# A latent attention recut into 16 units of 18 steps, with an f32 weighted sum and the neighbouring work between the steps

**Profile.** How to read it: one execution, slowest core, us unless ns; L and a number is a source line. 1 busy time by engine, 2 the same in 40 slices (tenths; PEclk the granted TensorE clock), 3 DMA queues, 4 the chain that set the end, 5 groups by cost and what they waited for, 6 DMA issues and landing times.

```text
span 2915.8 us, 36900 instructions
## 1 busy us (share of the span) xinstructions
PE 2560.2 (88%) x12388; PEld 1984.6 (68%) x12388; DVE 1615.5 (55%) x3256; ACT 1429.9 (49%) x2464; POOL 691.0 (24%) x524
## 2 busy tenths in 40 slices
PE   4797896896974655888799999999999999999999
PEld 3565565665653244566488888888888888888887
DVE  5745646546549966666466555445444444444444
ACT  3474574574654622343366544444444444444443
POOL 4773773854840041543100000000000000000000
PEclk9698697897896976899899999999999999999999
DMA  2000000000010000000200000000000000000000
GB/s 85 1 1 2 1 1 2 1 1 2 1 31 0 0 16 3 1 2 2 58 12 12 9 14 12 12 15 12 12 11 15 12 12 12 15 11 4 8 22 30
DMA packets 44196, 34.30 MB, mean 12 GB/s; under 512 B 18608, under 2 KB 39524, under 8 KB 43876
## 3 DMA queue, kind: packets, MB, share of 16 engines
q1 hardware_dynamic: 44004, 31.87, 3.9%
HBM read 27.33 MB, written 4.19 MB: 11 GB/s over the span
## 4 chain that ended last, share of the span: by engine, by line
PE 50%; DMA 0%; DVE 0%; ACT 0%; SPq 0%; issue 0%; DVEq 0%
PE psum L1920 24%; PE psum L1933 17%; PE psum L1935 8%; DMA rawe<-in_L_ffn_W_dram 0%; PE psum L1897 0%; PE psum L825 0%; SPq L1651 0%; DVE X L1768 0%; PE psum L1905 0%; DVE X L1774 0%; DVE WS L1693 0%; ACT L1859 0%; ACT WS L1827 0%; ACT hF L1859 0%; ACT hS_hi L1862 0%
## 5 line engine op out<-in xcount | busy, mean ns | idle before, releaser
L1933 PE MATMUL psum<-WS,hS_hi 128*128 128x512 f32 x2048 | 748.6, 399 | 0.2 <-DVE X L1774 0.2
L1744 DVE TENSOR_TENSOR hS_lo<-hF,hS_hi 128x512 fp32r<-128x512 f32 x512 | 348.7, 690 | 657.4 <-ACT hS_hi L1862 656.1
L1859 ACT ACTIVATE hF<-psum,b 128x512 f32<-128x512 f32 x512 | 353.2, 690 | 723.8 <-PE psum L1920 723.7
L1920 PE MATMUL psum<-zT_hi,WS 128*128 128x512 f32 x2048 | 643.5, 395 | 2.5 <-DVE zT_lo L1705 2.5
L1935 PE MATMUL psum<-WS,hS_lo 128*128 128x256 f32 x2048 | 573.1, 280 | 0.0
L1933 PEld LDWEIGHTS psum<-WS,hS_hi 128*128 128x128 f32 x2048 | 384.3, 188 | 100.1 <-DVE X L1774 10.4
L1935 PEld LDWEIGHTS psum<-WS,hS_lo 128*128 128x128 f32 x2048 | 386.1, 189 | 21.3
L1920 PEld LDWEIGHTS psum<-zT_hi,WS 128*128 128x128 f32 x2048 | 349.4, 188 | 70.2 <-issue 2.9
L1862 ACT ACTIVATE hS_hi<-psum,b 128x512 fp32r<-128x512 f32 x512 | 349.1, 682 | 0.0
L1920 PE MATMUL psum<-zT_lo,WS 128*128 128x512 f32 x1024 | 319.8, 393 | 0.0
L1920 PEld LDWEIGHTS psum<-zT_lo,WS 128*128 128x128 f32 x1024 | 192.8, 188 | 46.0
(11 more groups left out here) (326 smaller groups left out, 3929.3 us busy)
## 6 DMA issues: line engine op xcount, KB each, us to landing
rawe<-in_L_ffn_W_dram SPq DMA_DIRECT2D x64, 256.0 KB, 2.7
X<-in_x_dram SPq DMA_DIRECT2D x4, 1024.0 KB, 11.0
out_dram<-X SPq DMA_DIRECT2D x8, 512.0 KB, 2.9
b<-in_L_ffn_b_dram SPq DMA_DIRECT2D x1, 1024.0 KB, 7.5
H<-in_L_ffn_w_down_dram SPq DMA_DIRECT2D x1, 704.0 KB, 7.5
H<-in_L_ffn_w_gate_dram SPq DMA_DIRECT2D x1, 640.0 KB, 4.7
H<-in_L_ffn_w_up_dram SPq DMA_DIRECT2D x1, 640.0 KB, 5.9
rWl<-in_L_xattn_Wlkv_dram SPq DMA_DIRECT2D x1, 512.0 KB
```

Source lines behind the costliest of these rows:

```text
L1744: dve.tensor_tensor(hS["lo"][:, m % NH, :], hF[:, m % 2, :], f32(hS["hi"][:, m % NH, :]), ALU.subtract).then_inc(s["hs"], 1)
L1859: act.activation(hF[:, m % 2, :], bank[4 + m % 2][:], ACT.Gelu_apprx_tanh, bias=bias)
L1920: i = pe.matmul(bank[4 + m % 2][:], w1(x, e % 2, kk, f), zT[y][:, kk, c * CH:(c + 1) * CH], start=j == 0, stop=j == 5)
L1933: pe.matmul(bank[t].rearrange("p (x d) -> p x d", x=2), hS["hi"][:, m % NH, t * P:(t + 1) * P], w2_both(e % 2, f), start=f == 0, stop=False)
```

**Old kernel.**

- median of three runs: 2925.5 us
- the profiled execution: 2917.56 us, span 2915.8 us, mean granted clock 0.922
- latent attention in the span: about 47 to 862 us
- TensorE, weight loads: busy 2560.2 us (88%), 1984.6 us (68%)
- VectorE: 1615.5 us (55%)
- ScalarE: 1429.9 us (49%)
- GpSimd: 691.0 us (24%)

**Computes.**

```python
xn = layernorm(ctx) * g + b                      # (4, 77, 192)
ln = layernorm(layernorm(x)) * g + b             # (4, 1024, 256)
q  = ln @ Wq.T
kv = concatenate([xn @ Wkv.T, ln @ Wlkv.T], axis=1)   # 77 + 1024 keys
q, k, v = split_heads(...)                       # 4 heads of 64
qn = rmsnorm(q, qn_g) * 64 ** -0.5
kn = rmsnorm(k, kn_g)
attn = softmax(where(mask, qn @ kn.T, -max))     # (4, 4, 1024, 1101)
x = x + (attn @ v) @ Wo.T + bo
```

**Modification.** The weighted sum uses f32 weights and f32 values in one matmul. The loop over batches is unrolled and runs over 16 units (batch, head) of 18 steps. In the steps of a unit the next unit's heads are turned (steps 1 to 5), its context scores and coarse maxima are made (steps 6 to 16), two tile pairs of the next batch are projected in the first two units of a batch and one in the third (from steps 7 and 12), and one pair of output tiles of the batch before is projected (steps 15 to 17). K, Q and V have two buffers. Keys and queries are turned before they are scaled by gamma and split, and the shift rows reach the tile QB by DMA. The diff, cut to its core:

```diff
+    V = sb("V", [P, 2, NK, H0, E0 + 2])
+    PR = sb("PR", [P, 4, CH])
+    TURNS = {1: 0, 2: 1, 3: 2, 4: 3, 5: 4}
+    COARSE = {7: 0, 8: 1, 9: 2, 11: 3, 12: 4, 13: 5, 15: 6, 16: 7}
+    def pair_at(u, st):
+        b, h = divmod(u, H0)
+        p = 2 * h + (0 if st == 7 else 1)
+        return (b + 1) * NP + p if b + 1 < B and st in (7, 12) and p < NP else None
...
         @block.sync
+                    for t in range(TC):
+                        o = (half * TC + t) * P
+                        sp.dma_start(f32(QB[E0:E0 + 1, v % 2, o:o + P]), f32(RW[t:t + 1, n % 2, :])).then_inc(s["rd"], 16)
...
         @block.gpsimd
-                pool.wait_ge(s["kept"], (b + 1) * N1)
-                pool.wait_ge(s["GF"], (b + 1) * N1)
-                    ... (VL, VH from V)
-                for m in range(NB):
-                    if low_made(0, m)[0] == "pl":
-                        low_part(pool, b, m)
...
         @block.vector
+            def low_turned(v, c):
+                dve.wait_ge(s["th"], 5 * v + c + 1)
+                src = bank[(6, 7)[c % 2]]
+                if c < 3:
+                    o, w = (KOFF + c * CH, CH) if c < 2 else (0, C)
+                    dve.scalar_tensor_tensor(KA[E0:, v % 2, o:o + w], src[0:E0, 0:w], k.gam[0:E0, 1:2],
+                                             f32(KA[0:E0, v % 2, o:o + w]), ALU.mult, ALU.subtract).then_inc(s["tl"], 1)
+            def coarse_max(v, t):
+                dve.wait_ge(s["cs"], TB * v + t + 1)
+                dve.tensor_reduce(mc[:, t:t + 1], k.psum[:, 0:2, :], AX.XY, ALU.max).then_inc(s["cd"], 1)
...
         @block.scalar
-                        act.activation(PR[0:r, m % 2, :], bank[4 + m % 2][0:r, :], ACT.Exp, **bias)
-                        act.activation(PH[0:r, m % 4, :], bank[4 + m % 2][0:r, :], ACT.Exp, **bias).then_inc(s["ex"], 1)
+            def high_turned(v, c):
+                act.wait_ge(s["tc"], 5 * v + c + 1)
+                    act.activation(KA[0:E0, v % 2, o:o + w], src[0:E0, 0:w], ACT.Identity, scale=k.gam[0:E0, 1:2])
+                    act.activation(KB[0:E0, v % 2, o:o + w], src[0:E0, 0:w], ACT.Identity, scale=k.gam[0:E0, 1:2])\
+                        .then_inc(s["th"], 1)
+            def weights(m):
+                act.wait_ge(s["sc"], m + 1)
+                if m >= 4:
+                    act.wait_ge(s["av"], m - 3)
+                act.activation(PR[0:r, m % 4, :], bank[4 + m % 2][0:r, :], ACT.Exp, **bias).then_inc(s["ex"], 1)
...
         @block.tensor
-                    for i, (v, w) in enumerate(((VH, high), (VL, high), (VH, low))):
-                        mm = pe.matmul(bank[6][0:E0 + 1, :], v[0:r, kt, h, 0:E0 + 1], w,
-                                       start=kt == 0 and i == 0, stop=kt == NK - 1 and i == 2)
+                pe.matmul(bank[2 + q][0:E0 + 1, :], V[0:r, b % 2, kt, h, 0:E0 + 1], PR[0:r, m % 4, :],
+                          start=kt == 0, stop=kt == NK - 1).then_inc(s["av"], 1)
+            def coarse(v, t):
+                pe.wait_ge(s["tl"], 5 * v + 5)
+                if n:
+                    pe.wait_ge(s["cd"], n)
+                for c in range(2):
+                    i = pe.matmul(bank[c][:], QA[:, v % 2, t * P:(t + 1) * P], KA[:, v % 2, KOFF + c * CH:KOFF + (c + 1) * CH],
+                                  start=True, stop=True)
+                i.then_inc(s["cs"], 1)
+            for m in range(NM + LAG):
+                u, st = divmod(m, NS)
+                v = u + 1
+                if m < NM:
+                    scores(m)
+                if m >= LAG:
+                    weigh(m - LAG)
+                if st == 0:
+                    turn_row(u, 1)
+                if st == 4 and u:
+                    turn_sums(2 * u - 1)
+                if st == 13:
+                    turn_sums(2 * u)
+                if v < NU:
+                    if st in TURNS:
+                        turn_heads(v, TURNS[st])
+                    if st in (6, 8):
+                        context_scores(v, st // 2 - 3)
+                    if st in COARSE:
+                        coarse(v, COARSE[st])
+                    if st == 13:
+                        turn_row(v, 0)
+                for a in (7, 12):
+                    pr = pair_at(u, a)
+                    if pr is not None:
+                        if st == a:
+                            turn_z(pr)
+                        ts = tiles_of(pr)
+                        if st == a + 2:
+                            project_qk(ts[0])
+                        if st == a + 3:
+                            project_v(pr)
+                        if st == a + 4 and len(ts) == 2:
+                            project_qk(ts[1])
+                r = out_pair_at(u)
+                if r is not None:
+                    if st == 15:
+                        turn_out(r)
+                    if st == 17:
+                        project_out(r)
```

More of the change, by code:

```diff
@@ L331, in latent_attention @@
[L331 to L345, removed]
@@ L353, in latent_attention @@
-    names = ("z turned lnF split proj kept sq rnr rn G GF stacked kturned qturned kst qst "
-             "mm mneg bturned bst sc ex pl plv vs av ou oturned on o2turned otf osplit yo xadd dve pool bo init").split()
-    s = {n: k.sem(f"a_{n}") for n in names}
[L356 to L359, removed]
+    lnF = sb("lnF", [P, KD, 2, P])
+    lnS = {x: sb(f"ln_{x}", [P, KD, 2, P], F32R) for x in ("hi", "lo")}
+    QK = sb("QK", [P, 2, TB, 2 * H0, E0])
+    KX = sb("KX", [P, 2, H0, E0])
@@ new lines, in latent_attention @@
+    V = sb("V", [P, 2, NK, H0, E0 + 2])
+    SQ = sb("SQ", [P, 2, 2 * H0, E0])
+    ss = sb("ss", [P, 2 * NK, 2 * H0])
+    rn = sb("rn", [P, 2 * NK, 2 * H0])
+    QA = sb("QA", [P, 2, S], F32R)
+    QB = sb("QB", [P, 2, S], F32R)
+    KA = sb("KA", [P, 2, NKEY], F32R)
+    KB = sb("KB", [P, 2, NKEY], F32R)
+    mxc = sb("mxc", [P, TC, C])
+    m0 = sb("m0", [P, TB])
+    mc = sb("mc", [P, TB])
+    MN = sb("MN", [P, TB])
+    RW = sb("RW", [TC, 2, P], F32R)
+    PR = sb("PR", [P, 4, CH])
+    OU = sb("OU", [P, CH])
@@ L360, in latent_attention @@
+    rden = sb("rden", [P, TC])
+    O = sb("O", [P, 2, TB, D])
+    OS = {x: sb(f"OS_{x}", [P, 2, KD, P], F32R) for x in ("hi", "lo")}
+    names = ("z zt lnf ls pj pv qk vk ssr rn qn tc th tl cc cm cs cd mn rt rk rd sc ex av ou ot on o2 oh ol yo xa bo "
+             "dve init").split()
+    s = {n: k.sem(f"a_{n}") for n in names}
+    NQ = S // CH
+    NS = NQ * NK
+    NU = B * H0
+    NM = NU * NS
+    NP = (NK + 1) // 2
     LAG = 3
+    CTX = TB
+    ROW = 16 * TC
+    TURNS = {1: 0, 2: 1, 3: 2, 4: 3, 5: 4}
@@ L384, in coarse_banks, with pairs_by, tiles_by, tiles_of @@
-    def coarse_banks(h, t):
-        return 4 if h == 0 and t % 2 else 0
-    with nc.Block() as block:
+    def pair_at(u, st):
+        b, h = divmod(u, H0)
+        p = 2 * h + (0 if st == 7 else 1)
+        return (b + 1) * NP + p if b + 1 < B and st in (7, 12) and p < NP else None
+    def pairs_by(u):
+        b, h = divmod(u, H0)
+        return min(B * NP, (b + 1) * NP + min(2 * h, NP))
+    def tiles_by(u):
+        n = pairs_by(u)
+        return n // NP * NK + 2 * (n % NP)
+    def tiles_of(pr):
+        b, p = divmod(pr, NP)
+        return [b * NK + j for j in range(2 * p, min(2 * p + 2, NK))]
@@ L437, in _, with add_bias @@
+            def add_bias(b):
+                pool.wait_ge(s["z"], (b + 1) * NP)
+                for t in range(0, TB, 2):
+                    xt = k.X[:, b * TB + t:b * TB + t + 2, :]
+                    pool.tensor_tensor(xt, xt, k.bo0[:].unsqueeze(1).broadcast_to([P, 2, D]), ALU.add)\
+                        .then_inc(s["bo"], 1)
+            for b in range(B):
+                for j in range(NK):
+                    inverse_norm(b * NK + j)
+                add_bias(b)
         @block.vector
@@ new lines, in split_ln @@
+            def split_ln(pr):
+                dve.wait_ge(s["lnf"], pr + 1)
+                if pr >= 1:
+                    dve.wait_ge(s["pj"], tiles_of(pr)[0])
+                    dve.wait_ge(s["pv"], pr)
+                if len(tiles_of(pr)) == 2:
+                    parts = [(slice(0, P), slice(0, KD), slice(0, 2), slice(0, P))]
+                else:
+                    parts = [(slice(0, P), 0, 0, slice(0, C)), (slice(0, DC1), 1, 0, slice(0, C))]
+                for x in parts:
+                    link(dve.tensor_copy(lnS["hi"][x], lnF[x]))
+                    i = dve.tensor_tensor(lnS["lo"][x], lnF[x], f32(lnS["hi"][x]), ALU.subtract)
+                i.then_inc(s["ls"], 1)
@@ new lines, in split_out, with add_out @@
+            def split_out(r):
+                dve.wait_ge(s["oh"], r + 1)
+                dve.tensor_tensor(OS["lo"][:].rearrange("p t k q -> p (t k q)"), bank[out_pair_bank(r)][:],
+                                  f32(OS["hi"][:]).rearrange("p t k q -> p (t k q)"), ALU.subtract).then_inc(s["ol"], 1)
+            def add_out(r):
+                dve.wait_ge(s["yo"], r + 1)
```

(291 more changed lines are left out.)

602 lines of the change are left out of this document (213 added, 389 removed).

**Forecast.** The prediction took TensorE to bound the loops and short chains over all engines the stretches between. Units 552 us, start 62 and end 14 gave 628 in place of 815, 187 less, rounded to 180: 2745 us, range 2695 to 2815.

**After the run.** The edit saved 3.7% of the run time.

The changed kernel takes 2815.5 us (median of four runs, 2806.93 to 2816.27) against 2923.1 us before: the ratio is 0.9626 with a 95% interval of 0.9598 to 0.9654, so 108 us less. The profiled execution took 2816.15 us, with a span of 2814.4 us. The time lies at the upper end of the stated range, 2815 us, and the gain is 108 us where 180 were forecast.

What follows compares the result with a forecast made beforehand.

Steps and rivals of the forecast that it cites:

- That the loops are bound by TensorE and the stretches between by chains over several engines: Attention before the change: 72-step loops of 102 us, TensorE busy 97.7; between them, short chains over all engines.
- The stretch around a loop: Time in each batch outside its dense loop: some 83 us, TensorE busy for 56 us at a granted clock of 0.65.
- That the f32 matmul costs 0.455 us and frees 68 us: Weighted sum of each step: one f32 matmul at 0.455 us replaces three fp32r at 0.69, freeing 68 us over 288 steps.
- The waits between the queues: In the units, in-order queues make engines wait: 42 us with two pairs to project, 30 for the others, 552 in all.
- the allowance of 56 us for waits: Over the 16 units: the part of the forecast 552 us above TensorE's own work of 31 us a unit.
- The work before the first unit: First batch's projections, turns and maxima ahead of the loop: about 62 us.
- The turn of a coarse score and its maximum: Coarse scores have one pair of banks, so each waits for the last maximum: about 2 us a turn.
- The other side: Slower case: waits between steps keep TensorE at the 0.65 clock, 48 us a unit, 2955 us; chance of slower 0.03.
- The end of the attention: What remains of the attention after the loop of units: about 14 us.
- the forecast's own sum: Total for the changed stretch: 628 us in place of 815, 187 less, before rounding the gain down to 180.

**Why the gain came out at 108 us and not at 180.**

The main cause of the gain is the recut: the work that stood between the loops now fills the steps of one dense loop. Against it stands a weighted sum that became dearer on TensorE, which is the main reason why the gain fell short. With the f32 sum put alone into the kernel before, the time rose by 41 us, to 2965.4; 27 of them arose in the loops, and some 13 outside them, beside a VectorE cast that took 6.30 us in place of 0.85. From 2965.4, with the same sum, the changed kernel takes off 150 us, to 2815.5. Without those 13 the recut is worth some 135 us and the f32 sum costs 27. In the loop of units (one batch and head each, 18 steps) TensorE is busy for 592.6 of 618 us at a granted clock of 0.99. Before, some 100 us lay between two loops, and over the first such stretch TensorE was busy for 72.5 of 102.5 us at 0.65:

```profile
233.50:336.00 102.50, 72.52 (x310) 56.62 (x309) 67.38 (x137) 39.24 (x88) 47.12 (x35) 0.65 0.00 1
```

Point by point:

- **That the loops are bound by TensorE and the stretches between by chains over several engines.** Right in the main. With the turns and coarse maxima of each batch's first head made apart, the kernel took 66 us more, and in that piece a coarse score and its maximum took turns at 2.6 us. With the projections apart it took 33 us more. The stretch around a loop was put at 83 us and was some 100 (above); no term of the sum used it. The loops are not TensorE's alone: of the 49 us of work that the dearer sum adds, 27 showed in the time of the old loops.
- **That the f32 matmul costs 0.455 us and frees 68 us.** This is the step that failed. The four f32 records of the context attention, 1.82 us, were read as four matmuls and were two: that line has 96 matmuls in the program and 192 records in the trace. The changed kernel's step shows 0.86 us for one f32 matmul against 0.69 for three fp32r ones, 49 us more of TensorE work over 288 steps and not 68 less. With three fp32r matmuls for the sum in the new order, and no second exp and no subtraction, the kernel took 2780.5 us, 35 less. "FP8 and Floating Point Precision" of the Trainium skill, section "TensorE Precision Notes", has true FP32 as four passes through the array. By that, an estimate is 4 x 0.23 = 0.92 us; the trace has 0.86, and shows two records and no passes.
- **The waits between the queues.** The forecast took 42 us for a unit with two pairs of tiles to project and 30 for any other; the means were 44.7 and 35.4. So the units took 622 us and not 552. The price of the f32 sum alone would have added 288 x 0.405 = 117 us (from 0.455 to 0.86). The sum came out only 70 too low because its other terms, the allowance of 56 us for waits (552 less 16 x 31) above all, were 47 us too high. That the time came in at the edge of the range is therefore partly luck: two errors stood against each other. An allowance was not wrong in kind. With one fp32r matmul for the sum TensorE had 181 us less to do, and the time fell by 86 only.
- **The work before the first unit.** 62 us were forecast; it took about 70 (48 to 118 us of the span). The turn of a coarse score and its maximum was put at 2 us and took 2.6 at a granted clock of 0.50.
- **The other side.** The forecast named 2955 us in case the clock stayed at 0.65. It did not; the loop had 0.99.

The end of the attention, forecast at 14 us, took 14 us. Units too long by 70 us and the start by 8 make up 78 of the 79 us between the forecast's own sum (187 less) and the result.

**What to carry to other kernels.**

Count the instructions of a line in the program before dividing its time by the count in the trace: an f32 matmul leaves two records. In the old loops, which kept TensorE busy, one f32 matmul (0.86 us for 512 columns) in place of three fp32r ones (0.69 us) spared the other engines and cost 27 us. Whether the exact sum of three fp32r matmuls, with its second exp and its subtraction, would fit between the steps of the new order was not run: the kernel with three fp32r matmuls there, 35 us faster, leaves both out and is less exact. Short chains over several engines are worth more between the steps of a dense loop than alone: the first head's turns and maxima, at a granted clock of 0.50 for much of the piece when apart, gave 22 us a batch, and the projections, which kept 0.89 when apart, gave 11.

**What the runs showed of the hardware.**

An f32 matmul of 512 columns on 65 output rows shows as two matmul records and two weight loads, 0.43 us from start to start, 0.86 us together, whether in the new order or in the old; in fp32r the same matmul is one record at 0.23 us. The recorded durations, 592 and 392 ns, overlap the next record and are not the price. Where another matmul follows, its record can begin 0.46 us after the f32 matmul's and be longer instead, so the price is read over the whole step: 1.36 us for the sum and three coarse matmuls that take 0.50 us without it. The granted clock was 0.50 where TensorE and VectorE took turns at coarse scores and maxima, and 0.99 in the loop, where TensorE was idle for 25 of 618 us. A VectorE cast of 512 columns took 6.30 us where it ran beside eight GpSimd adds of 5.49 us together, and 0.85 us in the kernel before, where the adds came later; no run took this apart.
